# A decoder layer on one core: an own step order for each engine in the merged self-attention and key/value stage, and the context stored features first

## What was changed

Each engine gets a list of its own (`ON_PE`, `ON_ACT`, ...) that names, within a step, the order of the kinds of work, and for each kind how many steps behind its base place it comes. Most places move by a step or more. The softmax is two kinds, `exp_even` and `exp_odd`, which stand apart in the queues of ScalarE and VectorE. The host hands the context over transposed, features first; it is loaded in four pieces of 128 features by 512 tokens, the transpositions on TensorE fall away, and the split reads SBUF in place of PSUM. The value products now wait for all four pieces of the context. The rule for which earlier reader frees a shared PSUM bank now names up to two readers at the turn of a group. The instructions are otherwise the same.

```diff
-        LN, LN_T = (-10, -10, -9, -8), (-10, -9, -8, -7)
-        PROJ = (-6, -6, -2, 2, 6)
-        SPREAD = (-3, -1, 3, 7)
-        V, V_TURN = (-5,), (0,)
-        CT = (1, 3, 4, 5)
-        KEY = (7, 8, 9, 10, 12, 13, 14, 15)
-        VALUE = (5, 6, 7, 8, 12, 13, 15, 16)
-        SPLIT = (1, 2, 3, 4, 5, 6, 8, 9, 9, 10, 10, 11, 11, 12, 13, 14)
...
-            unit("softmax", 0)
-            put("ln", LN)
-            put("krope", KEY, 2)
-            put("w", SPLIT)
-            unit("dense_out", 17, 4)
...
-            unit("turn", 1)
-            unit("pv", 2)
-            unit("score", -1, 8, 2)
...
+        AT = {
+            "unit": (0, 1, 2, 3, 4, 5, 6, 7, 8, 9, 10, 11, 12, 13, 14, 15),
+            "pair": (-1, 1, 3, 5, 7, 9, 11, 13),
...
+            "dense": (16, 17, 18, 19),
+            "y": (17, 18, 19, 20),
+            "ln": (-10, -10, -10, -9),
+            "lnT": (-10, -10, -8, -7),
+            "proj": (-6, -6, -3, 1, 5),
+            "spread": (-3, -3, -1, 5),
+            "v": (-4,),
+            "v_turn": (1,),
+            "ct": (2, 2, 3, 3),
+            "ct_next": (-1, 0, 9, 11),
+            "ck": (6, 7, 8, 9, 12, 12, 15, 15),
+            "cv": (3, 4, 5, 5, 11, 13, 14, 16),
+            "w": (2, 2, 3, 3, 5, 5, 8, 9, 9, 10, 10, 11, 11, 12, 14, 14),
+            "cs": (0,),
+        }
+        ON_PE = (
+            ("v_turn", "v_turn", 0), ("v", "v", 0), ("pv", "unit", 2), ("turn", "unit", 1),
+            ("score", "pair", 0), ("dense", "dense", 0), ("lnT", "lnT", 0), ("y", "y", 0),
+            ("ck", "ck", 0), ("proj", "proj", 0), ("cv", "cv", 0))
+        ON_ACT = (
+            ("lnT_out", "lnT", 1), ("krope", "ck", 3), ("dense_out", "dense", 1), ("w", "w", 0),
+            ("proj_out", "proj", 1), ("exp_odd", "odd", 0), ("ck_out", "ck", 1), ("cv_out", "cv", 1),
+            ("turn", "unit", 1), ("exp_even", "even", 0), ("v_turn_out", "v_turn", 0),
+            ("ct_out", "ct", -1), ("rope_hi", "proj", 2))
+        ON_DVE = (
+            ("exp_odd", "odd", 0), ("lnT_out", "lnT", 1), ("v_turn_out", "v_turn", 1), ("krope", "ck", 3),
+            ("ct_out", "ct", 0), ("exp_even", "even", 0), ("v_out", "v", 1), ("rope_lo", "proj", 3),
+            ("dense_out", "dense", 1), ("y_out", "y", 1), ("rope_lo_rest", "proj", 4),
+            ("proj_out", "proj", 1), ("norm", "norm", 0), ("ck_out", "ck", 1), ("ln", "ln", 0),
+            ("turn", "unit", 1))
...
-            def load_ctx(tile, t):
-                sp.dma_start(cin[:, t * D:(t + 1) * D], io["ctx"][bass.ds(tile * P, P), :]).then_inc(c_in[t].sem, 16)
+            def load_ctx(i, k, more=0):
+                sp.dma_start(cin[:, k % 2 * GT:(k % 2 + 1) * GT], io["ctx"][k * P:(k + 1) * P, bass.ds(i * GT + more * GT, GT)]).then_inc(c_in[k % 2].sem, 16)
...
-                if kind == "ct":
-                    pe.wait_ge(c_in[n % 2].sem, c_in[n % 2].at(i, n // 2))
-                    for k in range(KT):
-                        c = (n % 2) * D + k * P
-                        last = nc.tensor.transpose(bank[use][:, k * P:(k + 1) * P], cin[:, c:c + P], ident[:, :])
-                    last.then_inc(x_cp.sem, 1)
...
-                    pe.wait_ge(x_cl.sem, x_cl.at(i, t))
+                    pe.wait_ge(x_cl.sem, x_cl.at(i, 3))
...
                 if kind == "ct_out":
-                    act.wait_ge(x_cp.sem, x_cp.at(i, n))
+                    act.wait_ge(c_in[n % 2].sem, c_in[n % 2].at(i, n // 2))
...
-                    nc.scalar.activation(tile_of(cx_h, n), bank.of("ct", n)[:, :].rearrange("p (k t) -> p k t", k=KT),
-                                         ACT.Copy).then_inc(x_ch.sem, 1)
+                    nc.scalar.activation(cx_h[:, n * GT:(n + 1) * GT], cin[:, n % 2 * GT:(n % 2 + 1) * GT], ACT.Copy).then_inc(x_ch.sem, 1)
```

More of the change, by code:

```diff
@@ L405, in self_attention_and_keys_values @@
         cs_in = sig("cs_in", 1, 16)
-        x_cp, x_ch, x_cl = sig("k_ctxT_psum", 4), sig("k_ctxT_hi", 4), sig("k_ctxT_lo", 4)
+        x_ch, x_cl = sig("k_ctx_hi", 4), sig("k_ctx_lo", 4)
         k_p, k_sw, k_t1, k_t2, k_r = sig("k_psum", 8), sig("k_swapped", 8), sig("k_cos_term", 8), sig("k_sin_term", 8), sig("k_roped", 8)
@@ L417, in self_attention_and_keys_values @@
         UNITS, FIRST = 16, 6
-        LN, LN_T = (-10, -10, -9, -8), (-10, -9, -8, -7)
-        PROJ = (-6, -6, -2, 2, 6)
-        SPREAD = (-3, -1, 3, 7)
-        V, V_TURN = (-5,), (0,)
-        CT = (1, 3, 4, 5)
-        KEY = (7, 8, 9, 10, 12, 13, 14, 15)
-        VALUE = (5, 6, 7, 8, 12, 13, 15, 16)
-        SPLIT = (1, 2, 3, 4, 5, 6, 8, 9, 9, 10, 10, 11, 11, 12, 13, 14)
         CHUNK = [("v", 0, k) for k in range(KT)] + [("k", n) for n in range(4)]
         CHUNK += [("v", 1, k) for k in range(KT)] + [("k", n) for n in range(4, 8)]
-        steps = []
@@ L430, in self_attention_and_keys_values @@
[L430 to L443, removed]
-            unit("softmax", 0)
-            put("ln", LN)
-            put("krope", KEY, 2)
-            put("w", SPLIT)
-            unit("dense_out", 17, 4)
-            put("lnT_out", LN_T, 1)
-            put("ct_out", CT, 1)
-            unit("turn", 1)
-            unit("pv", 2)
-            unit("score", -1, 8, 2)
[L457 to L486, removed]
+        AT = {
+            "unit": (0, 1, 2, 3, 4, 5, 6, 7, 8, 9, 10, 11, 12, 13, 14, 15),
+            "pair": (-1, 1, 3, 5, 7, 9, 11, 13),
+            "even": (0, 2, 4, 6, 8, 10, 12, 14),
+            "odd": (1, 3, 5, 7, 9, 11, 13, 15),
+            "norm": (3, 5, 7, 9, 11, 13, 15, 17),
+            "dense": (16, 17, 18, 19),
[8 more added lines that the diff above has]
+            "ct_next": (-1, 0, 9, 11),
[4 rows of a table added]
+        }
@@ new lines, in self_attention_and_keys_values @@
+        ON_SP = (
+            ("ct_next", "ct_next", 0),
+            ("w", "w", 0),
+            ("spread", "spread", 0),
+            ("krope", "ck", 2),
+            ("cv_out", "cv", 1),
+            ("cs", "cs", 0),
+        )
+        ON_PE = (
+            ("v_turn", "v_turn", 0),
+            ("v", "v", 0),
+            ("pv", "unit", 2),
+            ("turn", "unit", 1),
+            ("score", "pair", 0),
+            ("dense", "dense", 0),
+            ("lnT", "lnT", 0),
+            ("y", "y", 0),
+            ("ck", "ck", 0),
+            ("proj", "proj", 0),
+            ("cv", "cv", 0),
+        )
@@ new lines, in self_attention_and_keys_values @@
+        ON_ACT = (
+            ("lnT_out", "lnT", 1),
+            ("krope", "ck", 3),
+            ("dense_out", "dense", 1),
+            ("w", "w", 0),
+            ("proj_out", "proj", 1),
+            ("exp_odd", "odd", 0),
+            ("ck_out", "ck", 1),
+            ("cv_out", "cv", 1),
+            ("turn", "unit", 1),
+            ("exp_even", "even", 0),
+            ("v_turn_out", "v_turn", 0),
+            ("ct_out", "ct", -1),
+            ("rope_hi", "proj", 2),
+        )
+        ON_POOL = (
+            ("rope_lo", "proj", 4),
+            ("lnT_out", "lnT", 0),
+            ("w", "w", 0),
+            ("krope", "ck", 2),
+            ("proj_out", "proj", 1),
+            ("ck_out", "ck", 1),
+        )
@@ new lines, in self_attention_and_keys_values @@
+        ON_DVE = (
+            ("exp_odd", "odd", 0),
+            ("lnT_out", "lnT", 1),
+            ("v_turn_out", "v_turn", 1),
+            ("krope", "ck", 3),
+            ("ct_out", "ct", 0),
+            ("exp_even", "even", 0),
+            ("v_out", "v", 1),
+            ("rope_lo", "proj", 3),
+            ("dense_out", "dense", 1),
+            ("y_out", "y", 1),
+            ("rope_lo_rest", "proj", 4),
+            ("proj_out", "proj", 1),
+            ("norm", "norm", 0),
+            ("ck_out", "ck", 1),
+            ("ln", "ln", 0),
+            ("turn", "unit", 1),
+        )
@@ new lines, in steps_of @@
+        def steps_of(order):
+            found = []
+            for s in range(FIRST, FIRST + UNITS):
+                for kind, base, lag in order:
+                    for n, place in enumerate(AT[base]):
+                        for ahead in range(2):
+                            if place + lag == s - ahead * UNITS:
+                                found.append((kind, n, ahead))
+            assert len(found) == sum(len(AT[base]) for _, base, _ in order)
+            return found
+        USES = ("lnT", "v", "v_turn", "proj", "dense", "y", "ck", "cv")
@@ L488, in turn_steps @@
+        uses = [x for x in steps_of(ON_PE) if x[0] in USES]
+        def turn_steps(i, steps):
             if type(i) is int:
@@ L493, in readers @@
             return {"lnT": [s_xl], "v": [s_v32], "v_turn": [s_vl], "proj": [s_t1], "dense": [s_cl],
-                    "y": [s_xr], "ct": [x_cl], "ck": [k_t1], "cv": [v_s]}[kind]
+                    "y": [s_xr], "ck": [k_t1], "cv": [v_s]}[kind]
         class Products:
             def __init__(self, i):
-                self.turn, self.run = i, turn_steps(i)
+                self.turn, self.run = i, turn_steps(i, uses)
```

(55 more changed lines are left out.)

## What the kernel has to compute

```python
x = x + attn(layernorm(x))            # 32 heads of 16, rotary, causal, within each 64 tokens
x = x + xattn(layernorm(x), ctx, ctx, pos, mask)   # 32 query heads, 8 key/value heads of 128
x = x + ffn(layernorm(x))             # int4 weights with group scales, 1792 wide

# inside attn
scores = where(mask, einsum('bqhd,bkhd->bhqk', q, k) / 16, min)
ctx = einsum('bhqk,bkhd->bqhd', softmax(scores), v)
out = einsum('bsh,oh->bso', ctx, w_dense) + b_dense

# inside xattn: what the changed stage computes of it
k = rope(ctx @ Wk)                    # ctx is (32, 64, 512), Wk and Wv are (512, 1024)
v = ctx @ Wv
```

## Where the time went without the edit

| quantity | before |
|---|---|
| time, median of 3 runs | 1943.9 us (1936.7 to 1948.7) |
| time of the profiled execution | 1944.5 us |
| its span in the trace | 1942.7 us |
| TensorE busy | 1749.3 us, 90% |
| VectorE busy | 1181.9 us, 61% |
| ScalarE busy | 1114.9 us, 57% |
| GpSimd busy | 859.1 us, 44% |
| granted TensorE clock, mean | 0.956 |

### One profiled run, no edit

How to read it: one execution, slowest core, us unless ns; L and a number is a source line. 1 busy time by engine, 2 the same in 40 slices (tenths; PEclk the granted TensorE clock), 3 DMA queues, 4 the chain that set the end, 5 groups by cost and what they waited for, 6 DMA issues and landing times. The chain is left out here.

```text
span 1942.7 us, 36047 instructions
## 1 busy us (share of the span) xinstructions
PE 1749.3 (90%) x12048; PEld 1294.6 (67%) x12048; DVE 1181.9 (61%) x1875; ACT 1114.9 (57%) x2845; POOL 859.1 (44%) x662
## 2 busy tenths in 40 slices
PE   4578888888788599999999999999999889999998
PEld 3356666666666477777777777777777655555555
DVE  6356656566654555655456555555456587778876
ACT  2456556656554365566555655566556556666664
POOL 0226335245242154454445544554445326666664
PEclk9689999899889899999999999999999999999999
DMA  6122222222222211102011111101010111111102
GB/s 231 54 93 88 94 83 83 82 88 78 77 87 99 65 33 44 44 16 60 22 43 43 42 33 43 43 11 59 27 43 23 44 55 39 44 43 39 42 0 87
DMA packets 101543, 113.02 MB, mean 58 GB/s; under 512 B 11968, under 2 KB 69952, under 8 KB 100800
## 3 DMA queue, kind: packets, MB, share of 16 engines
q1 hardware_dynamic: 96448, 110.18, 17.9%
q10 hardware_dynamic: 4992, 1.48, 0.3%
HBM read 87.52 MB, written 24.12 MB: 57 GB/s over the span
## 5 line engine op out<-in xcount | busy, mean ns | idle before, releaser
L1409 ACT ACTIVATE pr_x<-psX,mx_x 128x64 f32<-128x64 f32 x512 | 152.4, 324 | 220.8 <-DVE mx_x L1486 220.8
L1450 POOL TENSOR_TENSOR pr_x<-pr_x,rinv_x 128x512 f32<-128x512 f32 x64 | 66.8, 1043 | 401.8 <-DVE rinv_x L1492 401.8
L114 PE MATMUL psX<-xtx_h,wq_h 128*128 128x512 f32 x512 | 213.4, 417 | 3.9 <-issue 3.9
L1441 POOL TENSOR_TENSOR swx<-swx,sinx 128x512 f32<-128x512 f32 x128 | 173.4, 1355 | 92.1 <-ACT swx L1392 90.2
L114 PE MATMUL psX<-wo_h,ot_h 128*128 128x512 f32 x512 | 205.9, 402 | 0.0
L116 PE MATMUL psX<-xtx_h,wq_l 128*128 128x512 f32 x512 | 201.4, 393 | 0.0
L115 PE MATMUL psX<-xtx_l,wq_h 128*128 128x512 f32 x512 | 201.2, 393 | 0.0
L115 PE MATMUL psX<-wo_l,ot_h 128*128 128x512 f32 x512 | 199.7, 390 | 0.0
L116 PE MATMUL psX<-wo_h,ot_l 128*128 128x512 f32 x512 | 199.3, 389 | 0.0
L1444 POOL TENSOR_TENSOR t1x<-t1x,swx 128x512 f32<-128x512 f32 x128 | 179.8, 1405 | 18.7 <-POOL swx L1441 0.4
L1652 PE MATMUL psF<-xtf_h,wgu 128*128 128x512 f16 x448 | 171.1, 382 | 10.4 <-ACT gate_a L1697 3.8
(11 more groups left out here) (206 smaller groups left out, 4781.1 us busy)
## 6 DMA issues: line engine op xcount, KB each, us to landing
w_raw<-in_wv SPq DMA_DIRECT2D x32, 256.0 KB, 3.3
w_raw<-in_wk SPq DMA_DIRECT2D x32, 256.0 KB, 3.0
v_scratch<-v_out SPq DMA_DIRECT2D x32, 256.0 KB, 3.2
k_scratch<-k_out SPq DMA_DIRECT2D x32, 256.0 KB, 2.5
stage_x<-in_wq SPq DMA_DIRECT2D x32, 256.0 KB, 2.7
k_x<-k_scratch SPq DMA_DIRECT2D x32, 256.0 KB, 3.4
v_x<-v_scratch SPq DMA_DIRECT2D x32, 256.0 KB, 3.4
stage_x<-in_wo SPq DMA_DIRECT2D x32, 256.0 KB, 2.6
```

What stands on the lines that cost most here:

```text
L114: nc.tensor.matmul(out, wh, xh, start=first, stop=False)
L1409: last = nc.scalar.activation(pr[:, o:o + S], psS[n][:, c * S:(c + 1) * S], ACT.Exp, bias=mx[:, n * 8 + c:n * 8 + c + 1], accum_out=sums[: ...
L1441: nc.gpsimd.tensor_tensor(sw[:, o:o + GT], sw[:, o:o + GT], sinx[:, c:c + GT], ALU.mult).then_inc(s_t2.sem, 1)
```

## Forecast, written ahead of the run

TensorE was taken to set the merged stage's pace without being full, losing time to gaps and a lower clock. Transposition 11, gaps 19 and clock 10 sum to 40 us, so 1944 - 40 = 1904 us, range 1864 to 1940.

## Timing with the edit

New time over old: 0.9548, so faster.

The changed kernel takes 1854.8 us (median, 1850.7 to 1858.1) against 1942.2 us for the kernel before (1936.7 to 1948.7): a ratio of 0.9548, 95% interval 0.9511 to 0.9585, so about 87 us less. The profiled executions have spans of 1851.5 and 1942.7 us.

A forecast was written before the change was run, and what follows sets the result against it.

The forecast's parts named there:

- What bounds the stage: Merged stage, about 560 us: TensorE sets the pace without being full, losing about 95 us in gaps and 40 us in clock.
- What surely goes: Merged stage: the transposition of the context goes, 11.2 us of TensorE's own time and 2.1 us of wait ahead.
- A fifth of the gaps closes: Merged stage: of TensorE's scattered gaps, about 95 us in all, a fifth closes, about 19 us.
- TensorE's three largest waits: Merged stage: score product behind odd subtraction, 12.2 us; projections behind input split, 12.1; probabilities' transposition behind the previous split, 11.0.
- A quarter of the clock's loss: Merged stage: of about 40 us lost to slower matmuls after gaps, a quarter, about 10 us, comes back.
- The way to the other side: Merged stage: fixed queue order blocks short work, value products wait for all context; 64 us lost, about 1990 us; slower: 0.08.
- The later stages are not touched: Behind the merged stage: the change was to leave the time as it was; no size given.

## Afterwards

### Why the prediction was wrong

The direction was right and the size wrong: 1904 us was predicted, with a range of 1864 to 1940 us, and 1854.8 us was measured, below the range. 40 us were to be gained and 87 us were. The step that failed is the share of the gaps that would close: a fifth, 19 us, where TensorE's idle time fell by 59.0 us.

The main cause of the measured outcome is that the new order of each engine's queue and the new places of the work (the steps in which it is set, and the distances behind them) fit one another, so that TensorE finds its next piece of work ready more often. Its idle time fell from 193.4 to 134.4 us of the span. The other parts of the 91.2 us between the profiled executions are 11.2 us of transpositions and 21.0 us of faster matmuls, at a clock of 0.98 in place of 0.92 in the middle of the stage. That the orders matter is shown by setting queues back to the common order, the one that all engines shared before, with everything else new: TensorE's alone costs 55 us, SyncE's and GpSimd's together 88 us, ScalarE's, set near the common one, 126 us; nearly all of them together 253 us, so that the kernel is 165 us slower than before. So the new places don't gain without the new orders, and the new layout with old places and common order doesn't either (1947.5 us).

- *What bounds the stage.* The prediction said that TensorE sets the pace without being full, and loses time in gaps and in a lower clock after them. This was right: VectorE and ScalarE have the same work before and after (1181.9 and 1184.9 us, 1114.9 and 1119.5 us), and the time came from TensorE's gaps and from its clock.
- *"What surely goes" is the transposition of the context, 11.2 us of TensorE and 2.1 us of wait.* Wrong as a sure gain. With the new layout alone the kernel took 1947.5 us, 0.3% more than before: TensorE had 8.7 us less to do and 11.1 us more idle time. Work taken off an engine that has gaps can come back as waiting, and here all of it did. In the whole change the 11.2 us are gone from its busy time; what they would cost there wasn't measured.
- *A fifth of the gaps closes, 19 us.* This is the step that failed by most. It had no row behind it. The traces give 59 us less idle time, all of it by the end of the merged stage, where it was 148.5 us and became 89.5 us. The prediction named TensorE's three largest waits, 35 us together. Two of them all but vanished (12.2 to 0.8 and 12.1 to 1.5 us) and the third only moved (11.0 to 13.5 us). The three together give back 19.5 us, just what the prediction allowed for all gaps; the other 40 us came from the many smaller waits, which it counted among the gaps and gave no price. Nor did it price the other engines' queues: ScalarE stood for 170 us for the softmax's maximum and subtraction, which is 3 us in the change. That wait is a mark and not a cause by itself: in the kernel with only the new layout it was 182 us, and with ScalarE's exponentials moved back there it fell to 10 us and the time stayed.
- *A quarter of the clock's loss, about 10 us.* The term was half of what was measured: TensorE's busy time fell by 21.0 us beyond the transpositions. The prediction tied it to the gaps, and the two did go together: a clock of 0.92 with 60.8 us idle in the 380 us from 100 to 480 us before, 0.98 with 27.4 us after.
- *The way to the other side,* a gap more in each unit because fixed orders block short work, about 1990 us (its own terms add up to 1995). It didn't happen in the change, but an order that doesn't fit the places does cost time: moving the even units' softmax back at the old places cost 32 us over the layout alone, and the near-common order at the new places reached 2110 us.
- *The later stages are not touched.* Nearly: behind the merged stage the span is 4 us longer, all of it in TensorE's busy time at a slightly lower clock. Single runs differ by more than that.

Neither half gained alone where it was tried. Setting the softmax of even and odd units together in the change costs 39 us; setting it apart at the old places costs 32 us. ScalarE's and SyncE's own orders at the old places and distances cost 29 us over the layout alone; the other three queues' own orders weren't timed there, so that orders without places can't gain is shown only in part. Which single pieces of work in a queue carry the most, and whether new steps or new distances matter more, stays open, and so does a common order on VectorE alone, which wasn't timed. The Trainium skill ("Trainium Architecture — The Big Picture", Inside one NeuronCore) says that each engine has its own instruction stream and meets the others only through semaphores; the runs agree, since setting back the order of SyncE and GpSimd, with no other queue touched, took the whole 88 us away.

### What to carry to other kernels

Where several engines work through one common list, look at what each queue stands for at its head, not only the one with the most work: here a consumer at the same position as its producer waited for it in most steps (51 waits in the 64 units), and all that stood behind it in the queue waited too. Tune the order in each queue and the distances together and judge them only together, for each half that was tried alone was slower here, and taking work off an engine that has gaps gave nothing. Don't count a wait that goes away as time gained until TensorE's idle time falls as well.

### What was not expected of the hardware

- The order in which SyncE issues its loads and stores and GpSimd does its small work is worth 88 us of 1855, with the same bytes moved (113.00 MB). With both queues set back TensorE waits 25.1 us for the spread self keys (3.4 us in the change) and ScalarE 94.3 us for weights (21.3 us).
- TensorE's busy time for the same 11984 instructions runs from 1717.1 to 1780.7 us over the change and the experiments, and the granted clock of the whole run from 0.971 (134.4 us idle) to 0.914 (331.7 us idle). In between the two don't follow each other strictly: at about the same idle time, 201.1 and 204.5 us, the clock was 0.945 with SyncE's and GpSimd's queues set back and 0.956 with the new layout alone.
